# Last attention of a six-stage kernel: loads of the loop issued from ScalarE's queue, output panels split earlier

### What is the reference?

```python
def _L1_xattn_ref(latents, context, Wq, Wk, Wv, Wo):   # 32 heads of 128, 4 key/value heads
    hidden_states = concatenate([context, latents], axis=1)          # 8 x (512 + 32) x 512
    q = (latents @ Wq).reshape(b, q_len, 4, 8, 128)
    k = (hidden_states @ Wk).reshape(b, kv_len, 4, 128)
    v = (hidden_states @ Wv).reshape(b, kv_len, 4, 128)
    scores = einsum('bqhgd,bkhd->bhgqk', q, k) * scale
    attn = softmax(scores, axis=-1)
    out = einsum('bhgqk,bkhd->bqhgd', attn, v)
    return out @ Wo                                                    # Wo: 4096 x 512
```

### Which lines change?

The loads of the loop (contexts, latent values, panels) move from SyncE's list into ScalarE's, at the end of an item, with the same kind of waits; SyncE's loop keeps the transposes alone. The items at which loads are issued and panels split change, as do the landing buffer of each panel and the place of its halves. At the entrance, VectorE makes the low half of the first probabilities before it splits the last query panel, and TensorE's wait for the queries of panel 5 moves from ahead of item 0 to the places that use them. A unit's steps wait for one chunk of the context each, where the first waited for all four. In the third stage two of the four splits of the down weights come later by two tiles, and the third by one.

```diff
-DOWN_SPLIT_AT = {2: 0, 5: 1, 7: 2, 10: 3}
+DOWN_SPLIT_AT = {4: 0, 6: 1, 8: 2, 10: 3}
-CONTEXT_AT = {4: 5, 13: 6, 23: 7}
-VALUES_AT = {9: 3, 17: 4, 25: 5, 33: 6, 41: 7}
-LOAD_PANEL_AT = {5: 0, 34: 1, 40: 3, 43: 2, 48: 4, 54: 5, 56: 6, 58: 7}
-PANEL_AT = dict(enumerate((33, 35, 37, 39, 41, 43, 45, 47, 50, 51, 52, 53, 53, 54, 54, 55,
-                           55, 56, 56, 57, 57, 58, 58, 59, 59, 60, 60, 60, 61, 61, 62, 62)))
+CONTEXT_AT = {5: 5, 14: 6, 24: 7}
+VALUES_AT = {9: 3, 17: 4, 26: 5, 33: 6, 41: 7}
+LOAD_PANEL_AT = {8: 0, 31: 1, 35: 2, 38: 3, 44: 4, 48: 5, 50: 6, 53: 7}
+PANEL_LAND = ((2, 1), (2, 2), (0, 10), (2, 3), (1, 10), (0, 11), (2, 4), (1, 11))
+PANEL_AFTER = {1: 0, 3: 1, 5: 2, 6: 3, 7: 4}
+PANEL_AT = dict(enumerate((24, 26, 28, 29, 33, 34, 35, 36, 45, 45, 46, 46, 47, 47, 48, 48,
+                           49, 50, 50, 51, 52, 52, 53, 54, 55, 55, 56, 56, 57, 57, 58, 58)))
-        wo_at = [(16, 20), (32, 36), (80, 84), (104, 108), (112, 116), (88, 92), (24, 40), (96, 100)]
+        wo_at = [(16, 32), (20, 36), (104, 108), (24, 40), (88, 92), (80, 84), (112, 116), (96, 100)]
@@ SyncE, loop
             for n in range(B * NITEM - 1):
                 transposes(n + 1)
-                if n in CONTEXT_AT:
-                    load_context(CONTEXT_AT[n])
-                if n in VALUES_AT:
-                    load_values(VALUES_AT[n])
-                if n in LOAD_PANEL_AT:
...
@@ ScalarE
+            prob_hi(0)
             queries(NPANEL - 3)
-            prob_hi(0)
+            def fetch_context(b):
+                act.wait_ge(lo_done, KT * (CSEQ[b - 2] + 1))
+                u = land_of(CSEQ[b])
+                act.dma_start(land[u], cT_v[:, b]).then_inc(land_in[u], 16)
+            def fetch_values(b):
+                act.wait_ge(pv_ready, (b - RING + 1) * NKV)
+                latent_values(act, b)
+            def fetch_panel(c):
+                if c == 0:
+                    act.wait_ge(qp_ready, 2 * NPANEL)
+                elif c in PANEL_AFTER:
+                    act.wait_ge(panel_split, KT * (PANEL_AFTER[c] + 1))
+                else:
+                    act.wait_ge(lo_done, KT * (CSEQ[5 + c // 2] + 1))
+                u = PANEL_LAND[c][0]
+                act.dma_start(land[u], wo_v[:, c]).then_inc(land_in[u], 16)
@@ ScalarE, end of item n
                 if n + 2 < B * NITEM:
                     exp_of(n + 2, r)
+                if n in CONTEXT_AT:
+                    fetch_context(CONTEXT_AT[n])
+                if n in VALUES_AT:
+                    fetch_values(VALUES_AT[n])
+                if n in LOAD_PANEL_AT:
+                    fetch_panel(LOAD_PANEL_AT[n])
@@ VectorE, entrance
-            queries(NPANEL - 3)
...
+            for i in range(2):
+                query_half(NPANEL - 3, i, 6 + i)
             prob_lo(0)
+            split_lo_of(QSEQ[NPANEL - 1], range(KT))
@@ TensorE
                 if part == 0:
                     pe.wait_ge(lo_done, KT * (QSEQ[c] + 1))
-                    if half >= 3:
-                        pe.wait_ge(qp_lo, 2 * (NPANEL - 2) + half - 2)
+                    pe.wait_ge(qp_lo, 2 * (NPANEL - 2) + half - (2 if half >= 3 else 3))
...
-                if u % NITEM == 0 and k == 0:
-                    pe.wait_ge(lo_done, KT * (CSEQ[u // NITEM] + 1))
+                if u % NITEM == 0:
+                    pe.wait_ge(lo_done, KT * CSEQ[u // NITEM] + k + 1)
...
-                    if NPANEL - 2 <= n + 2 < NPANEL:
+                    if n + 2 < NPANEL:
                         pe.wait_ge(qp_lo, 2 * (n + 3))
...
-                pe.wait_ge(ot_lo, pair)
+                if pair:
+                    pe.wait_ge(ot_lo, pair)
+                else:
+                    pe.wait_ge(qp_lo, 2 * (NPANEL - 2))
...
             queries(NPANEL - 3)
-            pe.wait_ge(qp_lo, 2 * (NPANEL - 2))
             for n in range(B * NITEM):
                 item(n)
```

More of the change, by code:

```diff
@@ L459, in panel_chunks, with latent_values @@
             return [chunk for chunk, at_item in PANEL_AT.items() if at_item == n]
+        cT_v = dram["ctxT"].rearrange("b (t p) n -> p b t n", p=P)
+        def latent_values(engine, b):
+            rows = slice(S * (b % 4), S * (b % 4) + S)
+            for part, half in enumerate((vl_hi, vl_hi, vl_lo)):
+                engine.dma_start(vb[b % RING][part * S:(part + 1) * S], half[rows, b // 4]).then_inc(vb_in[b % RING], 16)
         block = ctx.enter_context(nc.Block())
@@ L467, in load @@
                 sp.dma_start(dst, src).then_inc(signal, 16)
-            cT_v = dram["ctxT"].rearrange("b (t p) n -> p b t n", p=P)
             wq_v = dram["wq"].rearrange("(t p) (c n) -> p c t n", p=P, c=NPANEL)
-            wo_v = dram["wo"].rearrange("(c t p) n -> p c t n", p=P, c=NPANEL)
             def load_landing(seq, src):
                 load(land[land_of(seq)], src, land_in[land_of(seq)])
[L476 to L479, removed]
             load(x, dram["x"].rearrange("(t p) n -> p t n", p=P), x_in)
@@ L521, in _ @@
                     for b in range(RING):
-                        latent_values(b)
+                        latent_values(sp, b)
             for b in range(RING, RING + 2):
@@ L525, in _ @@
                 load_landing(CSEQ[b], cT_v[:, b])
[L527 to L538, removed]
             def transposes(n):
@@ L985, in _ @@
             exp_of(1, 1)
+            prob_hi(0)
             queries(NPANEL - 3)
-            prob_hi(0)
+            wo_v = dram["wo"].rearrange("(c t p) n -> p c t n", p=P, c=NPANEL)
+            def fetch_context(b):
[14 more added lines that the diff above has]
+                act.dma_start(land[u], wo_v[:, c]).then_inc(land_in[u], 16)
             def panel_hi(chunk):
@@ L991, in panel_hi @@
                 if k == 0:
-                    act.wait_ge(land_in[(c + 2) % 3], 16 * (c // 3 + 1 + (9 if c % 3 else 0)))
-                    if c == 2:
+                    u, count = PANEL_LAND[c]
+                    act.wait_ge(land_in[u], 16 * count)
+                    if c == 5:
                         act.wait_ge(unit_lo, (B - 1) * NITEM + 4)
                         act.wait_ge(vb_in[(B - 1) % RING], 48 * ((B - 1) // RING + 1))
-                act.activation(wo_hi[c][:, k], land[(c + 2) % 3][:, k], ACT.Copy, scale=WS).then_inc(panel_half, 1)
+                act.activation(wo_hi[c][:, k], land[PANEL_LAND[c][0]][:, k], ACT.Copy, scale=WS).then_inc(panel_half, 1)
             def item(b, i):
@@ L1422, in panel_lo @@
                 dve.wait_ge(panel_half, chunk + 1)
-                dve.scalar_tensor_tensor(wo_lo[c][:, k], land[(c + 2) % 3][:, k], WS, wo_hi[c][:, k], ALU.mult,
+                dve.scalar_tensor_tensor(wo_lo[c][:, k], land[PANEL_LAND[c][0]][:, k], WS, wo_hi[c][:, k], ALU.mult,
                                          ALU.subtract).then_inc(panel_split, 1)
```

### What did one profiled run look like?

The page is one execution under the profiler, slowest core; times in us unless marked ns, Lnnn a source line. Parts: engine busy times, 40 slices in busy tenths (PEclk is TensorE's granted clock), DMA queues, the critical chain, the costliest instruction groups (busy, mean ns, idle before and its releaser), DMA issues.

```text
span 560.2 us, 10799 instructions
## 1 busy us (share of the span) xinstructions
PE 521.7 (93%) x4264; PEld 316.1 (56%) x4264; DVE 382.9 (68%) x735; ACT 316.9 (57%) x603; POOL 124.5 (22%) x288
## 2 busy tenths in 40 slices
PE   4779989979999999879999999999999969999997
PEld 4337854545554688755545555555455535589453
DVE  4766788777795457676657667767668873896224
ACT  3871865746573556576657666767668762635100
POOL 1330150357553000212221122111212210400000
PEclk9889999979999999999999999999999999999999
DMA  7999111002002236658484575487784978490001
GB/s 264 387 390 347 48 30 48 2 8 70 4 2 75 76 102 222 183 84 227 92 160 88 82 164 85 90 152 162 162 165 85 230 144 311 172 379 12 1 0 37
DMA packets 106033, 74.83 MB, mean 134 GB/s; under 512 B 79904, under 2 KB 83232, under 8 KB 105856
## 3 DMA queue, kind: packets, MB, share of 16 engines
q1 hardware_dynamic: 105408, 74.15, 49.3%
q10 hardware_dynamic: 576, 0.01, 0.1%
HBM read 53.95 MB, written 0.52 MB: 97 GB/s over the span
## 4 chain that ended last, share of the span: by engine, by line
PE 62%; DVE 15%; DMA 9%; SPq 5%; ACT 5%; POOL 2%; issue 2%; ACTq 0%; DVEq 0%; POOLq 0%
PE ps L1590 17%; PE ps L1592 16%; PE ps L1591 16%; DMA mem<-mem 7%; PE ps L1764 4%; SPq L548 3%; DVE mem L1126 2%; DMA mem<-in_ctxT 2%; DVE mem L1405 2%; PE ps L1989 2%; SPq L467 1%; PE ps L1638 1%; PE ps L2008 1%; SPq L549 1%; ACT mem L769 1%
## 5 line engine op out<-in xcount | busy, mean ns | idle before, releaser
L1590 PE MATMUL ps<-mem 128*128 128x512 f16 (+5 forms) x880 | 270.8, 317 | 16.1 <-DVE mem L1126 5.3
L1591 PE MATMUL ps<-mem 128*128 128x512 f16 (+5 forms) x880 | 276.6, 317 | 0.0
L1592 PE MATMUL ps<-mem 128*128 128x512 f16 (+5 forms) x880 | 269.8, 317 | 0.0
L1590 PEld LDWEIGHTS ps<-mem 128*128 128x128 f16 (+2 forms) x880 | 86.1, 98 | 77.2 <-issue 10.7
L1592 PEld LDWEIGHTS ps<-mem 128*128 128x128 f16 (+2 forms) x880 | 86.1, 98 | 56.0 <-issue 1.1
L1591 PEld LDWEIGHTS ps<-mem 128*128 128x128 f16 (+2 forms) x880 | 85.1, 98 | 52.4 <-issue 1.8
L1388 DVE TENSOR_REDUCE mem<-ps 128x1 f32<-128x544 f32 x64 | 46.0, 720 | 43.4 <-PE ps L1592 43.1
L974 ACT ACTIVATE mem<-mem 128x544 f16<-128x544 f32 x64 | 47.6, 745 | 36.5 <-DMA mem<-mem 29.4
L1405 DVE SCALAR_TENSOR_TENSOR mem<-mem 128x544 f16<-128x544 f32 x64 | 51.1, 799 | 21.6 <-ACT mem L974 21.3
L964 ACT ACTIVATE mem<-ps,mem 128x544 f32<-128x544 f32 x64 | 45.2, 706 | 14.0 <-POOL mem L673 13.8
L744 ACT ACTIVATE mem<-ps 128x512 f16<-128x512 f32 x64 | 38.0, 593 | 26.3 <-PE ps L1592 26.1
(11 more groups left out here) (173 smaller groups left out, 595.6 us busy)
## 6 DMA issues: line engine op xcount, KB each, us to landing
mem<-in_wo SPq DMA_DIRECT2D x9, 1024.0 KB, 5.9
mem<-in_ctxT SPq DMA_DIRECT2D x8, 1024.0 KB, 6.4
mem<-in_wq SPq DMA_DIRECT2D x8, 1024.0 KB, 5.4
mem<-in_ctx SPq DMA_DIRECT2D x7, 1024.0 KB, 14.5
mem<-in_ffn_gate SPq DMA_DIRECT2D x1, 2496.0 KB, 8.7
mem<-in_ffn_up SPq DMA_DIRECT2D x1, 2496.0 KB, 13.0
mem<-in_ffn_down SPq DMA_DIRECT2D x1, 2304.0 KB, 9.3
mem<-in_wq SPq DMA_DIRECT2D x1, 2048.0 KB, 15.6
```

Source lines behind the costliest of these rows:

```text
L1590: pe.matmul(dst, l_hi, r_hi, start=first, stop=False)
L1591: pe.matmul(dst, l_hi, r_lo, start=False, stop=False)
L1592: return pe.matmul(dst, l_lo, r_hi, start=False, stop=last)
```

### How long did it take before?

| | |
|---|---|
| time, median of 3 | 562.01 us (561.74 to 565.62) |
| the profiled execution | 562.41 us, span 560.2 us |
| TensorE busy | 521.7 us (93%) |
| VectorE busy | 382.9 us (68%) |
| ScalarE busy | 316.9 us (57%) |
| GpSimd busy | 124.5 us (22%) |
| DMA, mean rate | 134 GB/s |
| 230 to 510 us: TensorE busy | 267.92 of 280 us |
| granted TensorE clock in 230 to 510 us | 1.00 in every stretch of 10 us |

### What happened to the run time?

Run time went up by 2.0%.

| | before | after |
|---|---|---|
| median | 561.88 us | 574.18 us |
| ratio of the times | | 1.0198 (1.0148 to 1.0249) |
| profiled execution, span | 562.41, 560.2 us | 575.15, 572.7 us |
| TensorE busy | 521.7 us | 522.1 us |

The change makes the kernel 2.0% slower, some 11 us by the ratio (the medians differ by 12.3 us). TensorE's busy time is the same within half a microsecond; what has grown is its waiting inside the loop of the last attention.

A forecast was written before the change was run, and what follows sets the result against it. TensorE was taken to set the pace in the last attention, so only its gaps could be won: 4.5 + 2 + 1 - 1 = 6.5 us at best, less half a microsecond, so 6 us off 562.0: 556.0 us, range 551.5 to 561.5.

The forecast's parts named there:

- The step that failed: In the last attention's loop, SyncE no longer queues loads ahead of transposes: perhaps 1 us of TensorE's 3.2 us transpose waits gained.
- The way to the other side: ScalarE, blocked by waits and issues, delays the softmax; TensorE waits 0.1 us at each of 64 items: 563.5 us, chance 0.07.
- The earlier panel splits: In the last attention's loop, moving panel chunks earlier nearly removes TensorE's 4.7 us of waits for VectorE's split: 4.5 us gain.
- The 1 us priced for VectorE at items 45 to 48: In the last attention's loop, VectorE gets two chunks per item and is reckoned close to full: 1 us lost.
- The new order at the entrance: At the last attention's entrance, taking the four-chunk split from in front of TensorE's restart was worth about 2 us.
- down splits: The later splits of the down weights in the third stage were priced at zero.

### Why was the prediction wrong?

The prediction was 556.0 us, 551.5 to 561.5; 574.18 us was measured, where the kernel before took 561.88.

**The main cause.** The kernel before issues a 1 MB load on SyncE's list, behind both transposes of an item's probabilities. With the loads on ScalarE's list nothing orders them against the transposes. ScalarE reaches the end of item n before SyncE has issued the transposes of item n + 1, so at 9 of 11 loads the load went out 0.4 to 1.1 us behind item n's low transpose and ahead of item n + 1's pair. That low transpose landed within 1.1 us of the load, 5.5 to 9.4 us after its issue where it takes 2.6 alone (before, it took over 4.5 us at 1 of 11). TensorE waits for it to weigh the values, and the softmax of a later item waits for it before it rewrites its buffers. TensorE's waits for transposes rose from 3.2 to 20.0 us. Putting the loads back on SyncE behind the transposes, all else as after the change, brought 563.0 us (1.0025 of before). Leaving them on ScalarE and only making it wait until SyncE had issued the transposes brought 564.5 us (1.0039). Putting them on SyncE between the two transposes of an item brought 580.3 us (1.0332). So the place of a load in the order of the transposes makes the loss; a second queue or ScalarE's time for issues is not needed for it.

How much a wrong place costs depends on the rest. In the kernel before, with its old tables and entrance, the same move alone took 566.6 us (1.0059). So about 0.6% is the move's own, and some 1.1% more came only together with the rest of the change. That the new tables bring more loads onto a low transpose (9 of 11 against 6) fits this, but was not tested by itself.

**The step that failed.** "SyncE no longer queues panel, context and value loads ahead of transposes, which may give 1 us of the 3.2." The position behind one item's transposes kept a load off that item; the prediction read SyncE's list as a delay and not as an order. The term was 1 us of gain and came out, beside the rest of the change, at about 9 to 10 us of loss (2.0% against 0.25 to 0.4%). The trace of the kernel before held the warning: a low transpose took 2.6 us as a rule and up to 6.6 us, most of the late ones behind a load, and the prediction did not ask which transposes a load would meet once another engine issued it.

**The way to the other side.** The prediction named ScalarE's issues and waits as the danger, with 15 us of issues spread over the loop and 563.5 us as the time, at a chance of 0.07 for slower by over 1%. (Its 0.1 us at each of 64 items is 6.4 us, which from 556.0 gives 562.4 and not 563.5.) An issue of a panel load took ScalarE 0.38 us and not 0.58. That the softmax would be late was right, the reason was not: with a wait added that held ScalarE for 38.3 us in all until the transposes were issued, the kernel went from 574.2 to 564.5 us.

**The earlier panel splits, forecast as 4.5 us of gain.** The mechanism was right: the 4.7 us of TensorE's waits for it are gone, also with the loads back on SyncE, and after the change the last two stretches of the old loop (450 to 470 us) show TensorE busy for 10.00 us each. Its size was not: with the loads on SyncE the new tables were worth some 2.6 us, with overlapping intervals, and one of their splits made ScalarE wait 5.4 us for panel 1 there. The 1 us priced for VectorE at items 45 to 48 did not show: TensorE has no wait for VectorE in the loop after the change.

**The new order at the entrance, forecast as 2 us of gain.** Wrong by sign. Entrance, waits by chunk and down splits without the rest made the kernel 0.7% slower (566.0 us), and the down splits alone changed nothing (0.9988, 0.9959 to 1.0017), as priced. The wait for VectorE's splits at the entrance went, 2.5 us, as forecast; but a wait of 2.9 us for a transpose came there, so that all waits at the entrance fell only from 4.5 to 3.2 us, and TensorE's waits for transposes in the loop rose from 3.2 to 7.4 us. Why they rose is open.

**One queue or two.** The Trainium skill, DMA: Bandwidth & Descriptors, section "Issuing engines are not separate DMA queues", says that DMAs of all issuing engines run on the same 16 engines and interleave, and that spreading them saves only the time of the issue. The runs agree: with the loads behind the transposes, the kernel took 564.5 us on ScalarE's queue and 563.0 on SyncE's. The same page, section "Queues, rings and completion order", has each DMA engine take turns between the queues that have work. That fits a transpose issued 1.06 us ahead of a load on the other queue and landing with it (354.46 us, the load 354.13). The runs do not show the turns themselves, and a transpose behind a load on the same queue landed with it too (360.56 us, the load 359.92).

### What carries over to other kernels?

Before loads are moved to another engine's list, write down what they stood behind. If short transfers on the critical path were issued ahead of them, give the new issuer a signal from the old one; here this one wait was worth 1.6%, though it held the engine for 3.5 us each time. Set the tables of loads and splits for the place that the load really has: here a split two items behind its load waited 5.4 us once the load went out one item later. And when the gaps of an engine are summed up as a gain, ask what it will wait for next: here 2.5 us of waiting for VectorE at the entrance became 2.9 us of waiting for a transpose.

### What did the runs show of the hardware?

A DMA transpose of the half-precision probabilities of one item took 2.4 to 2.6 us from issue to landing with nothing beside it, and up to 9.4 us with a 1 MB load issued 0.8 us after it. The load itself took 8.25 us there, and 5.7 to 6.8 us elsewhere in that trace. A load issued 1.3 us or more after a low transpose mostly left it at 2.4 to 3.8 us; with loads on ScalarE's queue, one issued 0.4 to 0.9 us after it brought it to 4.8 to 9.4 us, and at 1.0 to 1.2 us both were seen (2.5 to 7.5 us). What decides it there is open.

A transpose issued behind a 1 MB load that was still under way landed 0.3 to 1.0 us after it (once 2.1 us), on the same queue as on the other: before, high transposes 0.7 to 1.8 us behind a load took 4.3 to 7.1 us, and with the signal, 2.3 to 3.6 us behind it, 2.6 to 5.7 us.

The granted clock of TensorE was 0.83 in 440 to 450 us, a stretch in which it was busy for 6.39 us only, and 1.00 in the stretches about it. It fell after a wait: TensorE was busy for 0.00 us in 442 to 444, and the clock was 0.50, the lower of its two levels, in 446 to 448. It was also 0.87 in 230 to 240 us and 0.96 in 240 to 250, where the kernel before had 1.00. Over 240 to 480 us it was 0.99 after and 1.00 before, and over the whole span 0.990 and 0.988, so the clock is a small part of the loss.
